# Two of the eight early pieces of the inverse transform along w change places

**Profiler page.** One profiled execution on the slowest core, in us unless ns is written; L12 is line 12 of the kernel. 1 busy time (PEld: TensorE's weight loads), 2 busy tenths in 40 slices (PEclk: granted clock), 3 DMA queues, 4 the chain that ended last, 5 costly groups with the idle time before them and its releaser, 6 DMA issues.

```text
span 460.0 us, 11540 instructions; the slowest of 8 cores (455.1 to 460.0 us)
## 1 busy us (share of the span) xinstructions
PE 433.7 (94%) x4816; PEld 363.0 (79%) x4816; DVE 304.1 (66%) x589; ACT 163.6 (36%) x272; POOL 132.3 (29%) x101
## 2 busy tenths in 40 slices
PE   2898999999999998999787999999999999999997
PEld 2887889789887887878555788888888888888885
DVE  0354656568555784666996787777777777777762
ACT  1455464656447363573513121212121211212110
POOL 0001505021130632302311443434343434343430
PEclk9999999999999999999999899999999999999999
DMA  7998377987548877489425599988777778882213
GB/s 201 317 323 291 139 237 213 355 231 270 177 161 311 278 228 219 171 313 301 130 92 171 173 309 305 301 275 236 227 234 231 231 237 252 274 246 122 91 58 125
DMA packets 49862, 104.13 MB, mean 226 GB/s; under 512 B 3092, under 2 KB 36116, under 8 KB 41876
## 3 DMA queue, kind: packets, MB, share of 16 engines
q1 hardware_dynamic: 49812, 103.40, 69.8%
HBM read 69.83 MB, written 33.55 MB: 225 GB/s over the span
## 4 chain that ended last, share of the span: by engine, by line
PE 85%; DMA 6%; DVE 6%; issue 2%; ACT 0%; SPq 0%; DVEq 0%
PE ps L430 12%; PE ps L409 12%; PE ps L407 12%; PE ps L408 12%; PE ps L467 7%; PE ps L460 6%; PE ps L401 6%; PE ps L478 5%; DMA xbuf<-xw 5%; PE ps L443 3%; PE ps L441 3%; PE ps L442 3%; PE ps L451 3%; DVE q L645 1%; DVE modes L635 1%
## 5 line engine op out<-in xcount | busy, mean ns | idle before, releaser
L407 PE MATMUL ps<-u_hi,fuse_hi 128*128 128x512 f32 x256 | 102.1, 399 | 0.6 <-DVE ot_even L676 0.6
L409 PE MATMUL ps<-u_hi,fuse_lo 128*128 128x512 f32 x256 | 101.9, 398 | 0.0
L408 PE MATMUL ps<-u_lo,fuse_hi 128*128 128x512 f32 x256 | 101.7, 397 | 0.0
L700 POOL TENSOR_TENSOR q<-q,q_cut 128x704 f32<-128x704 f32 x21 | 37.7, 1796 | 149.8 <-DVE q_cut L648 149.8
L629 DVE TENSOR_TENSOR Y_lo<-ps,Y_hi 128x528 fp32r<-128x528 f32 x64 | 45.1, 707 | 50.9 <-ACT Y_hi L534 50.2
L430 PE MATMUL ps<-cst,xbuf 128*64 128x66 f32 x2048 | 67.2, 226 | 9.2 <-DMA xbuf<-xw 8.5
L430 PEld LDWEIGHTS ps<-cst,xbuf 128*64 128x64 f32 x2048 | 64.1, 140 | 13.5 <-issue 12.9
L720 POOL TENSOR_TENSOR u_lo<-u_odd,u_hi 128x512 fp32r<-128x512 f32 x32 | 41.2, 1287 | 78.5 <-ACT u_hi L523 78.5
L720 POOL TENSOR_TENSOR u_lo<-fuse_raw,u_hi 128x512 fp32r<-128x512 f32 x32 | 41.2, 1288 | 63.8 <-ACT u_hi L523 63.8
L409 PEld LDWEIGHTS ps<-u_hi,fuse_lo 128*128 128x128 f32 x256 | 48.4, 189 | 11.7
L534 ACT ACTIVATE Y_hi<-ps 128x528 fp32r<-128x528 f32 x64 | 39.1, 612 | 50.7 <-PE ps L430 50.7
(11 more groups left out here) (42 smaller groups left out, 566.0 us busy)
## 6 DMA issues: line engine op xcount, KB each, us to landing
xbuf<-xw SPq DMA_DIRECT2D x31, 1024.0 KB, 8.1
et<-spill SPq DMA_DIRECT2D x64, 256.0 KB, 4.6
xbuf<-xp SPq DMA_DIRECT2D x16, 1024.0 KB, 8.9
out<-ot_even SPq DMA_DIRECT2D x8, 1024.0 KB, 6.3
spill<-E_hi SPq DMA_DIRECT2D x14, 512.0 KB, 4.3
spill<-E_lo SPq DMA_DIRECT2D x14, 512.0 KB, 4.4
out<-ot_odd SPq DMA_DIRECT2D x7, 1024.0 KB, 6.4
xbuf<-xw SPq DMA_DIRECT2D x2, 512.0 KB, 7.5
```

The costliest lines, as they stand in the source:

```text
L407: mm(mix_out(o), w_hi, u_hi[m % 2][:, k, :], start=(k == 0), stop=False)
L408: mm(mix_out(o), w_hi, u_lo[m % 2][:, k, :], start=False, stop=False)
L409: return mm(mix_out(o), w_lo, u_hi[m % 2][:, k, :], start=False, stop=(k == CB - 1))
```

**Old kernel.**

| | before |
|---|---|
| median of 3 runs | 462.46 us |
| the profiled execution | 461.79 us |
| its span on the slowest core (core 5) | 460.0 us |
| spans of all cores | 455.1 to 460.0 us |
| TensorE matmuls busy | 433.7 us, 94% |
| VectorE busy | 304.1 us, 66% |
| ScalarE busy | 163.6 us, 36% |
| GpSimd busy | 132.3 us, 29% |
| granted TensorE clock, mean of the span by core | 0.992 to 0.996 |

**Task.**

```python
Z = jnp.fft.rfft2(x, axes=(-2, -1), norm='ortho')
hr, hi = _complex_linear(Zr, Zi, w1_real, w1_imag, b1_real, b1_imag)
hr = jax.nn.gelu(hr, approximate=False)
hi = jax.nn.gelu(hi, approximate=False)
yr, yi = _complex_linear(hr, hi, w2_real, w2_imag, b2_real, b2_imag)
yr = _softshrink(yr, LAM)
yi = _softshrink(yi, LAM)
mask = jnp.zeros((Hf, Wf), dtype=bool).at[:m1, :m2].set(True)[None, :, :, None, None]
Zr_out = jnp.where(mask, yr, Zr)
Zi_out = jnp.where(mask, yi, Zi)
y = jnp.fft.irfft2(Zr_out + 1j * Zi_out, s=(h, w), axes=(-2, -1), norm='ortho')
y = jnp.einsum('oc,bchw->bohw', fuse_w, y)
return x + y
```

**Patch.** Piece `(1, 2)` takes turn 5 and piece `(0, 3)` takes turn 6. The other six keep their turns.

```diff
-AHEAD = [(0, k) for k in range(FIRST)] + [(1, 0), (1, 1), (0, CB - 1), (1, 2), (1, CB - 1)]
+AHEAD = [(0, k) for k in range(FIRST)] + [(1, k) for k in range(FIRST)] + [(0, CB - 1), (1, CB - 1)]
 PIECES = AHEAD + [(m, k) for m in range(TILES) for k in range(CB) if (m, k) not in AHEAD]
 TURN = {piece: n for n, piece in enumerate(PIECES)}
```

**Outcome.** About level: a run takes 0.27% more time than it did.

The changed kernel takes 463.70 us (median of 9 runs), the kernel before 462.46 us; the ratio is 1.0027, with a 95% interval of 1.0017 to 1.0036. The change makes the kernel slower by about 0.3%. In a few executions of either kernel one die runs at a clear lower clock; the ratio leaves them out.

A forecast was written before the change was run, and what follows sets the result against it. TensorE was taken to bound the kernel, held up by a chain of other work. 1.1 us saved at full clock against 0.9 to 1.6 us of clock drop gave -0.2 to +0.5 us: 462.5 us, range 461.3 to 463.7 us.

The forecast's parts named there:

- The gap moves behind tile 0's last two pieces: TensorE, done with the last piece at about 254.4, waits some 3.5 us before the twelve products reading tile 0's fourth piece.
- Two savings: 0.4 us at the twelve products' start, and the 0.58 us wait for `ot_even` before tile 1's first product.
- At full clock the change would be worth 1.1 us: Twelve products and tile 2's first piece end at 261.2 against 262.36, so 1.1 us faster.
- The same drop: Clock at 0.50 behind the 3.5 us gap, now on the twelve products, unhidden: plus 0.9 to 1.6 us.
- the drop of about 1.5 us was mostly hidden: Clock 0.50 from 254.2 to 257.3 after the old 2.36 us gap, mostly hidden behind tile 0's fourth piece's chain.
- The strongest way to be slower: Longer gap holds half clock for about 5 us of work instead of 3: 1.4 us later, 463.9 us; slower: chance 0.24.

**Why the prediction was wrong.**

The main cause of the outcome is that TensorE's clock falls to half behind an idle gap that now stands right in front of twelve products, those that read tile 0's fourth piece, on which all later work hangs. These take 4.29 us (median of the cores) where they took 2.80 us. When nine products of repeated work filled most of that gap, and nothing else was changed, they took 2.87 us again, and the stretch from the end of the first half to tile 1's first product fell from 15.35 to 13.87 us. The order of the pieces itself doesn't cost: with the changed order on all engines, but the same nine products of the mix put behind tile 0's fourth piece instead of in front of it, the stretch was 13.53 us.

The prediction said no change, 462.5 us, and the kernel is slower by 0.27% (0.17 to 0.36%), at 463.70 us. The numbers of single stretches below are of one profiled execution of each kernel. Point by point:

- *The gap moves behind tile 0's last two pieces and grows to some 3.5 us.* Right. TensorE waits 3.23 us on core 7 and 3.46 us on cores 2 and 4, or the wait is in two parts of nearly the same sum (1.38 and 1.96 us on core 5).
- *Two savings, 0.4 us at the start of the twelve products and the 0.58 us that tile 1's first product waited for VectorE's first output, `ot_even`.* The second is right: the wait is gone on all cores. The first was 0.17 us (10.69 to 10.52 us after the first half's last matmul). The work put in front of the wait, 2.6 us, filled the wait of 2.36 us on core 5 just about; on the other seven cores the wait was 1.94 to 2.19 us, and tile 0's fourth piece now starts later there, at 5.84 us (6.14 us on core 7) instead of 5.38 to 5.63 us. The sum was made from the one core whose wait was longest.
- *At full clock the change would be worth 1.1 us.* Somewhat too much: 13.87 us with the gap filled, against 14.66 us before, is 0.8 us; the 0.2 us that the first saving lacked are most of the difference. And with the gap left open, over 3 us in sum, no core of the profiled execution kept full clock.
- *The same drop will fall on the twelve products and cost 0.9 to 1.6 us, so that the sum is -0.2 to +0.5 us.* This is the step that failed, in its size. The drop was foreseen and came on all eight cores. It cost 15.35 - 13.87 = 1.5 us in the median, near the upper end, and 15.63 - 13.90 = 1.7 us in the mean, above it, since on two cores the lower clock lasted through all twelve products, which took 5.25 us. Together with the smaller saving at full clock, the stretch is 0.7 us longer in the median and 0.94 us in the mean.
- *In the kernel before, the drop of about 1.5 us was mostly hidden.* Wrong. With nine repeated products in the old gap, which kept the clock up, and the order untouched, the stretch fell from 14.66 to 13.58 us. The slow nine products behind the wait had held back the last two pieces, by these VectorE, and by that the first `ot_even`. So the kernel before already paid 1.1 us, and the two savings of the second point are for the most part this same cost: with the clock kept up, the twelve products start 0.5 us earlier and the wait for `ot_even` is gone. The error didn't enter the sum, as that was taken from the measured start of tile 1's first product, but it hid where there was something to win.
- *The strongest way to be slower: half clock for some 5 us of work, 463.9 us.* It happened on two of the eight cores in the profiled execution. The measured time came within 0.2 us of that figure, but in part by luck: the slowest core of that execution had the shorter drop.

What stays open: of the 1.24 us between the medians, the mean core of the profiled executions accounts for about 0.84 us (0.94 in the stretch, less 0.1 later). That the rest comes from taking the slowest of eight more scattered cores is argued, not shown. The two kernels with repeated products and the one with the idle time in two gaps have a stretch shorter by 0.8 to 1.1 us than before, but their kernel times, 0.9996, 0.9988 and 0.9981 of the one before, have intervals that include 1. The span of the mean core over all their executions is shorter by 0.37 ± 0.31, 0.48 ± 0.41 and 0.56 ± 0.53 us, which gives the sign and only about half of the size. One reason may be that the clock didn't fall on every core in every execution of the kernel before: on 33 of 280 cores its mean was 0.998 or more. Another is that the profiled executions of the first and the third of these kernels were the fastest of their twelve. How much either makes isn't known.

**What to carry to other kernels.**

When a wait is filled with work from behind it, ask what that work used to cover: here it had covered the trip of the last piece through three engines, and the idle time came back there, longer and in front of work that nothing hides. Price an idle gap on TensorE by its length plus what half clock costs the work behind it, here 1.5 us. Where the idle time can't be avoided, try it in two gaps with work between them: the same jobs with 2.6 us of work between two gaps gave 13.53 us where the change gave 15.35 us. With only 0.6 us of work between the gaps, the clock still fell on five cores of eight. Read the waits of all cores before filling one, since the one on the slowest core may be the longest.

**What the runs showed of the hardware.**

The drop is not decided by the length of one gap alone. Gaps of 1.94 to 2.36 us dropped the clock on all eight cores in the profiled execution of the kernel before. A pair of 1.48 and 1.36 us with 0.6 us of work between dropped it on five cores and left it on three, in one execution of the same program. Once down, it stayed at 0.50 for over 3 us on most cores, and for over 6 us on cores 1 and 2 of the changed kernel.

Before the stretch, all kernels have, on most cores, a gap of about 1.9 us in front of an L460, and there too the clock fell on some cores only. In the kernel before, core 3 and then core 7, each with the L460 and the 3 us from it on:

```profile
224.27 2.07 PE L460 MATMUL ps<-modes,mlp_w 128*128 128x352 f32 x4 [1.89 <-DVE fuse_raw L607]
224.30:227.30 3.00, 3.00 (x24) 0.61 0.00 1
```

```profile
224.77 1.45 PE L460 MATMUL ps<-modes,mlp_w 128*128 128x352 f32 x4 [1.88 <-DVE fuse_raw L607]
224.80:227.80 3.00, 3.00 (x49) 1.00 0.03 8
```

In the profile of the kernel before it fell there on core 3 alone, in that of the changed one on five cores (on one of them, core 7, behind two shorter waits of 0.91 and 0.72 us), where TensorE's instructions are the same. From that L460 to L472 the cores that kept the clock took 20.4 us, the others 20.9 to 21.3 us. A single profile therefore carries such draws, here 0.5 to 0.8 us on a core, nearly as large as the effect studied, and the stretch had to be compared core by core.
